# A per-image FFT-filter block on eight cores: x loaded over two queues in pieces of four, two and one chunks, with W1, W2 and the second copy of x behind it

## The chip, the cores and the metric

The kernel runs on all 8 cores of one Trainium2 chip. Each core takes one image of the batch and the cores exchange nothing. The metric is the device time in microseconds (us) of the slowest core; lower is better. A profile is one execution, recorded on its slowest core, which is core 2 here.

## The reference

Per image of 64 channels x 256 x 256, in float32: a normalisation over pairs of channels, two 1x1 convolutions with a GELU between them, a filter on 4x4 patches by FFT, and the residual.

```python
def _L0_conv_ref(x, w1, b1, w2, b2, cweight):
    P = 4
    h = jnp.einsum('bchw,oc->bohw', x, w1) + b1[None, :, None, None]     # 64 -> 256 channels
    h = jax.nn.gelu(h, approximate=False)
    y = jnp.einsum('bchw,oc->bohw', h, w2) + b2[None, :, None, None]     # 256 -> 64
    b, c, H, W = y.shape
    y = y.reshape(b, c, H // P, P, W // P, P).transpose(0, 2, 4, 3, 5, 1)
    yf = jnp.fft.rfft2(y.astype(jnp.float32), axes=(3, 4), norm='ortho')
    yf = yf * (cweight[..., 0] + 1j * cweight[..., 1])
    y = jnp.fft.irfft2(yf, s=(P, P), axes=(3, 4), norm='ortho')
    return y.transpose(0, 5, 1, 3, 2, 4).reshape(b, c, H, W).astype(x.dtype)

def _gn(v, G=32, eps=1e-5):           # mean and variance over 2 channels x 256 x 256
    g = v.reshape(B_, G, C_ // G, H_, W_)
    m, s = mean(g, (2, 3, 4)), var(g, (2, 3, 4))
    return ((g - m) / jnp.sqrt(s + eps)).reshape(v.shape)

x = x + _L0_conv_ref(_gn(x), w1, b1, w2, b2, cweight)
```

## The kernel before

The host lays each image out twice. `x` is 128 partitions x 64 chunks x 512 elements, one row of 64 x 2 KB per partition; `xo` holds the same values in the order of the output, in 32 parts of 128 x 1024. `smalls` packs every small input, 697 columns on 128 partitions: W1 (256), W2 (256), the biases b1 and b2, `sel`, the filter weights `cw` and the tables `alpha` and `beta`.

The kernel has a load phase and a main phase. In the **load phase** SyncE (SP) issues `x` in 18 pieces, 15 of four chunks and then 2, 1 and 1 (`PIECES`), in order. At most four are in flight (`IN_FLIGHT`): piece n+4 is issued once piece n has landed. ScalarE's queue (ACT) loads `smalls` whole as its first act. VectorE (DVE) takes statistics of each chunk as its piece lands (bn_stats, L336), and at chunks 32, 48 and 56 (`MARKS`) condenses what it has so far to one triple (L280 to L291). After the last chunk it merges what is left, exchanges it between the partitions of a group (L296 to L302), writes `nmean` and `var`, GpSimd (POOL) makes `rstd`, and DVE folds it into W1 (`w1scaled`, L345 and L346) and begins to subtract the mean from the chunks (L309). Meanwhile POOL, TensorE (PE) and ACT build the filter taps `wconv` from `cw`, `alpha`, `beta` and `sel` (L219, L423, L259). PE keeps itself busy with idle products (L428): two for each of the last 24 chunks, as its statistics are counted, two after each of two later steps, and five behind `nmean` and the first centred chunks. Then it begins the first real product.

In the **main phase** PE runs, for each couple of chunks, W1 in four steps (`mm1`, L381), ACT the GELU (L232), PE W2 (`mm2`, L394), ACT a copy with the bias (L242), DVE a block transpose into `image` (L315), and after each eight chunks PE convolves four parts (L417), DVE adds the part of `xo` (L323) and SP stores it. The order on every engine is the order of the code; each wait is written out.

The first four parts of `xo` are issued by SP right behind the last piece of `x`, without a wait:

```python
for piece in range(IN_FLIGHT, len(LOADS)):
    sp.wait_ge(x_in[piece % IN_FLIGHT], 16 * (piece // IN_FLIGHT))
    load(piece)
for n in range(GROUPS):
    load_sums(n)
```

Here `PARTS` is the list of the widths of what `smalls` holds, in its order.

Of the kernel before, what the change touches and what calls it, by code (L numbers as in the profile page):

```python
# [12 lines left out]
B, C, H, W, HID = 8, 64, 256, 256, 256  # L13
CORES = B
PATCH = 4
POS = PATCH * PATCH
EPS = 1e-5
P = 128
SETS = HID // C
NI = 2  # L20
# [4 lines left out]
CH, CL = C // SQ, SQ  # L25
# [10 lines left out]
STAT = 6  # L36
FREQS = PATCH * (PATCH // 2 + 1) * 2 * 2
SEL = CH * 2
PARTS = (HID, SETS * C, SETS, 1, SEL, CL, P, POS)
TRIPLE = 3  # L40
HALF_CHUNK = STAT // TRIPLE
MARKS = (32, 48, 56)

PIECES = [4] * 15 + [2, 1, 1]
LOADS = [(sum(PIECES[:n]), chunks) for n, chunks in enumerate(PIECES)]
PACED = 24
IDLE = 2
# [6 lines left out]
LAG = 2  # L54
Y_IN_Z = (1, 3)
KEPT = 4
IN_FLIGHT = 4


def filter_tables():  # L60
# [25 lines left out]
def program(nc, x, xo, smalls, out):  # L86
    ctx = ExitStack()
    with ctx:  # L88
        def sb(name, shape, dt=F32):
            return ctx.enter_context(nc.sbuf_tensor(name, shape, dt))  # L90
# [4 lines left out]
        def sem(name):  # L95
            return ctx.enter_context(nc.semaphore(name))


        image = sb("image", [P, CHUNKS, CW])
# [6 lines left out]
        wconv = sb("wconv", [P, CL, C])  # L106
        small = sb("small", [P, sum(PARTS)])

# [10 lines left out]
        spare = sb("spare", [P, 1])  # L119

        ends = [sum(PARTS[:n + 1]) for n in range(len(PARTS))]
        w1, w2, b1, b2, sel, cw, alpha, beta = (small[:, e - n:e] for e, n in zip(ends, PARTS))
        w2 = w2.rearrange("p (s c) -> p s c", s=SETS)
        cw, alpha, beta = (t[0:CH * FREQS] for t in (cw, alpha, beta))

# [1 line left out]
        yps = ps("yps", [P, TWO, CW])  # L127
        zps = ps("zps", [P, NI, CW])

        small_in = sem("small_in")  # L130
        x_in = [sem(f"x_in{n}") for n in range(IN_FLIGHT)]
        xo_in = [sem(f"xo_in{n}") for n in range(SUMS)]
        x_out = [sem(f"x_out{n}") for n in range(SUMS)]
# [14 lines left out]
        transposed = sem("transposed")  # L148
        z_ready = sem("z_ready")
        z_added = sem("z_added")  # L150

        def turned(c):

            return image[:, c].rearrange("p (l b) -> p b l", b=BLK)
# [4 lines left out]
        def h_of(u):  # L159

            return zps[:] if u == LAG else hps[:, (u if u < LAG else u - 1) % 2]

        def y_of(j):
            return zps[:] if j in Y_IN_Z else yps[:]
# [5 lines left out]
        def sum_of(n):  # L170

            b, g = divmod(n, GROUPS)
            first = (b - 2) * BATCH + g * EVERY
            return image[:, first:first + EVERY] if b >= 2 else sums[:, g]
# [3 lines left out]
        @block.sync  # L178
        def _(sp):
            def load(piece):  # L180
                first, chunks = LOADS[piece]
                of = slice(first, first + chunks)
                sp.dma_start(image[:, of], x[:, of]).then_inc(x_in[piece % IN_FLIGHT], 16)  # L183

            def load_sums(n):
                sp.dma_start(sum_of(n), xo[:, n]).then_inc(xo_in[n % SUMS], 16)

            for piece in range(IN_FLIGHT):
                load(piece)
            for piece in range(IN_FLIGHT, len(LOADS)):  # L190

                sp.wait_ge(x_in[piece % IN_FLIGHT], 16 * (piece // IN_FLIGHT))
                load(piece)
            for n in range(GROUPS):
                load_sums(n)
            for n in range(LAST):

                sp.wait_ge(z_added, n + 1)
                sp.dma_start(out[:, n], sum_of(n)).then_inc(x_out[n % SUMS], 16)
                if 1 <= n <= GROUPS:  # L200

                    sp.wait_ge(x_out[n - 1], 16)
                    load_sums(n - 1 + GROUPS)
                if n % GROUPS == GROUPS - 1:
                    for m in range(n + GROUPS + 1, min(n + 2 * GROUPS, LAST) + 1):
                        load_sums(m)
            for i in range(NI):

                sp.wait_ge(z_added, LAST + 1 + i)
                sp.dma_start(out[:, LAST, i], sum_of(LAST)[:, i]).then_inc(x_out[LAST % SUMS], 16)  # L210
            for k in range(SUMS):

                sp.wait_ge(x_out[k], 16 * ((LAST + 1) // SUMS + (NI - 1 if k == LAST % SUMS else 0)))

        @block.gpsimd
        def _(pool):

            pool.wait_ge(small_in, 16)
            nc.gpsimd.tensor_tensor(scaled[:], cw.unsqueeze(2).broadcast_to([CH * FREQS, CL, POS]),  # L219
                                    beta.unsqueeze(1).broadcast_to([CH * FREQS, CL, POS]),  # L220
                                    ALU.mult).then_inc(scaled_ready, 1)

            pool.wait_ge(nhalf_ready, 1)
            pool.wait_ge(var_ready, 1)
            nc.gpsimd.tensor_tensor(rstd[:], var[:], nhalf[:], ALU.pow).then_inc(rstd_ready, 1)

        @block.scalar
        def _(act):
            def gelu(u):

                act.wait_ge(mm1_done, u + 1)
                nc.scalar.activation(hid[:, u % KEPT], h_of(u), ACT.Gelu,  # L232
                                     bias=b1[:, u % SETS:u % SETS + 1]).then_inc(gelu_done, 1)

            def copy_y(j):

                act.wait_ge(mm2_done, j + 1)
                if j >= 2:

                    act.wait_ge(transposed, TWO * (j - 1))  # L240
                if j < COUPLES - 1:
                    nc.scalar.activation(ysb[:, j % 2], y_of(j), ACT.Identity,  # L242
                                         bias=b2[:, 0:1]).then_inc(ycopied, TWO)
                else:
                    for a in range(TWO):
                        nc.scalar.activation(ysb[:, j % 2, a], yps[:, a], ACT.Identity,  # L246
                                             bias=b2[:, 0:1]).then_inc(ycopied, 1)

            act.dma_start(small[:], smalls).then_inc(small_in, 16)

            act.wait_ge(nhalf_ready, 1)
            nc.scalar.activation(spare[:], nhalf[:], ACT.Gelu)

            act.wait_ge(small_in, 16)
            act.wait_ge(taps_ready, 1)
            taps = zps[:, 0].rearrange("p (l o) -> p l o", o=POS)
            places = wconv[:].rearrange("p l (a o q) -> p a q l o", a=CH, o=POS)
            for n in range(SEL):
                last = nc.scalar.activation(places[:, n // 2, n % 2], taps, ACT.Copy, scale=sel[:, n:n + 1])  # L259
            last.then_inc(wconv_ready, 1)  # L260

            for u in range(LAG):
                gelu(u)
            for u in range(LAG, COUPLES * SETS + LAG):
                if u < COUPLES * SETS:
                    gelu(u)
                j, s = divmod(u - LAG, SETS)
                if s == SETS - 1:
                    copy_y(j)

        @block.vector
        def _(dve):
# [57 lines left out]
            for piece, (first, chunks) in enumerate(LOADS):  # L330
                if first in MARKS:
                    condense(max((0, *(m for m in MARKS if m < first))), first)

                dve.wait_ge(x_in[piece % IN_FLIGHT], 16 * (piece // IN_FLIGHT + 1))
                for c in range(first, first + chunks):
# [6 lines left out]
            centre(0)  # L342

            dve.wait_ge(rstd_ready, 1)
            V.tensor_scalar(w1scaled[:, 0:C], w1[:, 0:C], rstd[:], None, ALU.mult).then_inc(w1_scaled, 1)  # L345
            V.tensor_scalar(w1scaled[:, C:], w1[:, C:], rstd[:], None, ALU.mult).then_inc(w1_scaled, 1)  # L346
            for j in range(1, AHEAD):
                centre(j)
            for j in range(COUPLES):
                n = j - BATCH // TWO - 1  # L350
# [9 lines left out]
        def _(pe):  # L360
# [9 lines left out]
            def mm1(u):  # L370
                j, s = divmod(u, SETS)
                if s == 0:
                    pe.wait_ge(centred, TWO * (j + 1))
                if u < 2:
                    pe.wait_ge(w1_scaled, u + 1)
                if u > LAG:

                    pe.wait_ge(gelu_done, u - (2 if u <= 2 * LAG else 1))
                h = h_of(u)
                for a, i, _, own, there in tiles():  # L380
                    last = T.matmul(h[there, i], w1scaled[own, s * C:(s + 1) * C], image[own, TWO * j + a],  # L381
                                    start=True, stop=True)
                last.then_inc(mm1_done, 1)
# [34 lines left out]
                                        wconv[i * C:(i + 1) * C, l], channel(b, l, i), start=True, stop=True)  # L418
                last.then_inc(z_ready, 1)

            pe.wait_ge(small_in, 16)
            pe.wait_ge(scaled_ready, 1)
            T.matmul(zps[:, 0], alpha, scaled[:].rearrange("p l o -> p (l o)"),  # L423
                     start=True, stop=True).then_inc(taps_ready, 1)
# [1 line left out]
            def idle(products):  # L426
                for _ in range(products):
                    T.matmul(hps[:, 0, 0, 0:P], wconv[:, 0:2].rearrange("p l c -> p (l c)"),  # L428
                             wconv[:, 2:4].rearrange("p l c -> p (l c)"), start=True, stop=True)
# [13 lines left out]
            for c in range(TWO):  # L443

                pe.wait_ge(centred, c + 1)
                idle(IDLE_CENTRED)
            for u in range(LAG):
                mm1(u)
            for u in range(LAG, COUPLES * SETS + LAG):
# [4 lines left out]
                n = j - BATCH // TWO  # L454
# [52 lines left out]
```

## Time and profile before

| | us |
|---|---|
| time, three runs | 322.39, 322.68, 364.16 (median 322.68) |
| the profiled execution | 322.38 |
| its span on core 2, the slowest core | 320.6 |
| spans of the eight cores in it | 318.1 to 320.6 |
| around the span | 1.8 |
| first real product on PE | at 62.99 |

The span runs from the first to the last instruction of a core. The third run is one in which the cores of a die were slowed; it is not compared with.

### The profile page before, as it was taken

How to read it: one execution, taken by the hardware profiler on the slowest of the kernel's cores; microseconds unless marked ns; L12 is line 12 of the kernel's file. 1: busy time of each engine (PE TensorE's matmuls, PEld its weight loads, DVE VectorE, ACT ScalarE, POOL GpSimd, SP SyncE). 2: the span in 40 equal slices, each digit the busy share in tenths (PEclk: the TensorE clock that was granted, in tenths of full speed). 3: DMA queues.
4: the chain of work that ended last, by engine and by line, in shares of the span. 5: the costliest groups of instructions: out<-in, count | busy, mean ns of one | idle time of the engine just before them, and what ended most of it. 6: DMA issues, size and time to landing. Idle time of an engine off the chain costs nothing.

```text
span 320.6 us, 7061 instructions; the slowest of 8 cores (318.1 to 320.6 us)
## 1 busy us (share of the span) xinstructions
PE 267.9 (84%) x3188; PEld 130.9 (41%) x3188; DVE 164.8 (51%) x249; ACT 178.4 (56%) x167; POOL 2.1 (1%) x6
## 2 busy tenths in 40 slices
PE   0200067999999999999999999999999999999970
PEld 0000066733334444444444444444444444444450
DVE  0677979803444444444444444444455555555463
ACT  1200000088786677777667777777766777766720
POOL 0100000100000000000000000000000000000000
PEclk9999999999999999999999999999999999999998
DMA  7999999800000144893184129313911481157136
GB/s 161 310 338 337 328 342 288 293 7 0 2 0 2 67 147 134 198 319 118 75 206 190 68 70 257 135 67 93 290 79 67 111 285 67 65 126 272 67 129 265
DMA packets 12126, 51.14 MB, mean 160 GB/s; under 512 B 1344, under 2 KB 1344, under 8 KB 10176
## 3 DMA queue, kind: packets, MB, share of 16 engines
q1 hardware_dynamic: 11952, 50.34, 48.9%
q10 hardware_dynamic: 144, 0.36, 0.6%
q8 instruction: 25, 0.41, 0.5%
q14 instruction: 5, 0.04, 0.1%
HBM read 33.91 MB, written 16.78 MB: 158 GB/s over the span
## 4 chain that ended last, share of the span: by engine, by line
PE 78%; DMA 17%; DVE 2%; issue 1%; SPq 0%; ACT 0%; DVEq 0%
PE hps L381 34%; PE yps L394 32%; DMA image<-x 17%; PE zps L417 7%; PE zps L394 2%; PE hps L428 2%; DVE image L323 1%; DVE image L315 1%; SPq L183 0%; PE hps L417 0%; PE zps L381 0%; DVE stats L336 0%; ACT ysb L246 0%; DVEq L88 0%; DVE image L326 0%
## 5 line engine op out<-in xcount | busy, mean ns | idle before, releaser
L232 ACT ACTIVATE hid<-hps,small 128x1024 f32<-128x1024 f32 x127 | 141.4, 1114 | 115.8 <-PE hps L381 115.8
L381 PE MATMUL hps<-image,w1scaled 64*64 64x512 f32 x1016 | 134.4, 589 | 0.0
L315 DVE STREAM_TRANSPOSE image<-ysb 128x512 f32<-128x512 f32 x64 | 62.4, 1045 | 131.9 <-ACT ysb L242 129.5
L394 PE MATMUL yps<-hid,small 64*64 64x512 f32 x960 | 127.0, 589 | 0.0
L394 PEld LDWEIGHTS yps<-hid,small 64*64 64x64 f32 x960 | 39.7, 133 | 63.5 <-issue 62.3
L381 PEld LDWEIGHTS hps<-image,w1scaled 64*64 64x64 f32 x1016 | 42.3, 133 | 50.7 <-issue 50.6
L336 DVE BATCH_NORM_STATS2 stats<-image 128x6 f32<-128x512 f32 x64 | 39.4, 680 | 16.1 <-DMA image<-x 16.1
L428 PE MATMUL hps<-wconv 128*128 128x128 f32 x114 | 17.6, 309 | 31.8 <-DVE stats L336 31.8
L417 PEld LDWEIGHTS zps<-image,wconv 64*64 64x64 f32 x928 | 29.3, 133 | 14.1 <-issue 14.1
L242 ACT ACTIVATE ysb<-yps,small 128x1024 f32<-128x1024 f32 x29 | 32.1, 1106 | 0.1
L417 PE MATMUL zps<-image,wconv 64*64 64x128 f32 x928 | 31.3, 269 | 0.0
L428 PEld LDWEIGHTS hps<-wconv 128*128 128x128 f32 x114 | 15.6, 207 | 35.1 <-issue 30.6
L309 DVE TENSOR_SCALAR image<-image,nmean 128x512 f32<-128x512 f32 x64 | 26.8, 458 | 0.0
L323 DVE TENSOR_TENSOR image<-zps,image 128x1024 f32<-128x1024 f32 x20 | 23.8, 1192 | 0.0
L423 PE MATMUL zps<-scaled,small 96*128 96x512 f32 x2 | 2.0, 1128 | 11.7 <-POOL scaled L219 11.7
L323 DVE TENSOR_TENSOR sums<-zps,sums 128x1024 f32<-128x1024 f32 x8 | 9.6, 1195 | 0.0
L259 ACT ACTIVATE wconv<-zps,small 128x512 f32<-128x512 f32 x4 | 2.4, 690 | 11.2 <-PE zps L423 11.2
L394 PE MATMUL zps<-hid,small 64*64 64x512 f32 x64 | 8.3, 589 | 0.0
L423 PEld LDWEIGHTS zps<-scaled,small 96*128 96x128 f32 x2 | 0.5, 314 | 11.7 <-issue 11.7
L394 PEld LDWEIGHTS zps<-hid,small 64*64 64x64 f32 x64 | 2.4, 133 | 4.4 <-issue 4.4
L417 PE MATMUL hps<-image,wconv 64*64 64x128 f32 x64 | 2.0, 272 | 1.9 <-DVE image L315 1.9
L417 PEld LDWEIGHTS hps<-image,wconv 64*64 64x64 f32 x64 | 1.8, 133 | 2.2 <-issue 2.2
(34 smaller groups left out, 21.8 us busy)
## 6 DMA issues: line engine op xcount, KB each, us to landing
image<-x SPq DMA_DIRECT2D x15, 1024.0 KB, 12.6
image<-xo SPq DMA_DIRECT2D x24, 512.0 KB, 9.7
out<-image SPq DMA_DIRECT2D x23, 512.0 KB, 3.9
sums<-xo SPq DMA_DIRECT2D x8, 512.0 KB, 9.4
out<-sums SPq DMA_DIRECT2D x8, 512.0 KB, 3.7
image<-x SPq DMA_DIRECT2D x1, 512.0 KB, 12.5
image<-x SPq DMA_DIRECT2D x2, 256.0 KB, 8.9
out<-image SPq DMA_DIRECT2D x2, 256.0 KB, 4.2
```

Of the source, the lines that this page charges most:

```text
L232: nc.scalar.activation(hid[:, u % KEPT], h_of(u), ACT.Gelu, bias=b1[:, u % SETS:u % SETS + 1]).then_inc(gelu_done, 1)
L242: nc.scalar.activation(ysb[:, j % 2], y_of(j), ACT.Identity, bias=b2[:, 0:1]).then_inc(ycopied, TWO)
L259: last = nc.scalar.activation(places[:, n // 2, n % 2], taps, ACT.Copy, scale=sel[:, n:n + 1])
L309: V.tensor_scalar(image[:, c], image[:, c], nmean[:], None, ALU.add).then_inc(centred, 1)
L315: V.transpose(turned(TWO * j + a), ysb[:, j % 2, a]).then_inc(transposed, 1)
L323: V.tensor_tensor(part, z_of(n), part, ALU.add).then_inc(z_added, 1)
L336: done = V.bn_stats(stats[:, HALF_CHUNK * c:HALF_CHUNK * (c + 1)], image[:, c])
L381: last = T.matmul(h[there, i], w1scaled[own, s * C:(s + 1) * C], image[own, TWO * j + a], start=True, stop=True)
L394: last = T.matmul(y[own, h], w2[there, s], hid[there, u % KEPT, i], start=s == 0, stop=s == SETS - 1)
L417: last = T.matmul(z[h * C:(h + 1) * C, i, m * N:(m + 1) * N], wconv[i * C:(i + 1) * C, l], channel(b, l, i), start=True, stop=True)
L423: T.matmul(zps[:, 0], alpha, scaled[:].rearrange("p l o -> p (l o)"), start=True, stop=True).then_inc(taps_ready, 1)
L428: T.matmul(hps[:, 0, 0, 0:P], wconv[:, 0:2].rearrange("p l c -> p (l c)"), wconv[:, 2:4].rearrange("p l c -> p (l c)"), start=True, stop=True)
```

## The change

x comes in 26 pieces, eight of four chunks, fourteen of two and four of one. Even pieces are issued by SP and odd ones by ACT; on each queue four may be in flight, since `IN_FLIGHT` is 8 and piece n+8 waits for piece n. `smalls` is reordered and loaded in two DMAs on ACT's queue: the 185 columns that the biases and the taps need, behind ACT's first piece (semaphore `few_in`), and W1 and W2, 512 columns, behind ACT's last piece (`weights_in`). DVE waits for `weights_in` ahead of `w1scaled`, PE ahead of its first real product. SP waits until the last two pieces of x have landed before it issues the first four parts of xo.

```diff
-PARTS = (HID, SETS * C, SETS, 1, SEL, CL, P, POS)
+PARTS = (SETS, 1, SEL, CL, P, POS, HID, SETS * C)
+FEW = sum(PARTS[:-2])
-PIECES = [4] * 15 + [2, 1, 1]
+PIECES = [4] * 8 + [2] * 14 + [1] * 4
-IN_FLIGHT = 4
+IN_FLIGHT = 8
+QUEUES = 2
...
-            for piece in range(IN_FLIGHT):
+            for piece in range(0, len(LOADS), QUEUES):
+                if piece >= IN_FLIGHT:
+                    sp.wait_ge(x_in[piece % IN_FLIGHT], 16 * (piece // IN_FLIGHT))
                 load(piece)
-            for piece in range(IN_FLIGHT, len(LOADS)):
-                sp.wait_ge(x_in[piece % IN_FLIGHT], 16 * (piece // IN_FLIGHT))
-                load(piece)
+            for piece in range(len(LOADS) - QUEUES, len(LOADS)):
+                sp.wait_ge(x_in[piece % IN_FLIGHT], 16 * (piece // IN_FLIGHT + 1))
             for n in range(GROUPS):
                 load_sums(n)
...
-            act.dma_start(small[:], smalls).then_inc(small_in, 16)
+            def load(piece):
+                if piece >= IN_FLIGHT:
+                    act.wait_ge(x_in[piece % IN_FLIGHT], 16 * (piece // IN_FLIGHT))
+                of = piece_of(piece)
+                act.dma_start(image[:, of], x[:, of]).then_inc(x_in[piece % IN_FLIGHT], 16)
+
+            load(1)
+            act.dma_start(small[:, :FEW], smalls[:, :FEW]).then_inc(few_in, 16)
+            for piece in range(1 + QUEUES, IN_FLIGHT, QUEUES):
+                load(piece)
             act.wait_ge(nhalf_ready, 1)
             nc.scalar.activation(spare[:], nhalf[:], ACT.Gelu)
+            for piece in range(IN_FLIGHT + 1, IN_FLIGHT + 1 + QUEUES, QUEUES):
+                load(piece)
-            act.wait_ge(small_in, 16)
+            act.wait_ge(few_in, 16)
             act.wait_ge(taps_ready, 1)
...
             last.then_inc(wconv_ready, 1)
+            for piece in range(IN_FLIGHT + 1 + QUEUES, len(LOADS), QUEUES):
+                load(piece)
+            act.dma_start(small[:, FEW:], smalls[:, FEW:]).then_inc(weights_in, 16)
...
             dve.wait_ge(rstd_ready, 1)
+            dve.wait_ge(weights_in, 16)
...
+            pe.wait_ge(weights_in, 16)
             for u in range(LAG):
                 mm1(u)
```

On POOL and PE the wait for `small_in` becomes one for `few_in`.

SP's queue at the end of the load, before (`x_in0` to `x_in3` are the semaphores of the pieces; 128x1024 is a piece of two chunks):

```order
L183 DMA image<-x 128x2048 [waits x_in2]
L183 DMA image<-x 128x1024 [waits x_in3]
L183 DMA image<-x 128x512 [waits x_in0]
L183 DMA image<-x 128x512 [waits x_in1]
L186 DMA sums<-xo 128x1024 x4
```

The same place after:

```order
L189 DMA image<-x 128x1024 [waits x_in4]
L189 DMA image<-x 128x512 [waits x_in6]
L189 DMA image<-x 128x512 [waits x_in0]
L192 DMA sums<-xo 128x1024 [waits x_in1,x_in0]
L192 DMA sums<-xo 128x1024 x3
```

The first part of xo has gained a wait for the last two pieces of x; the three behind it stand in its queue.

ACT's queue from the start of the program to the first GELU, before:

```order
L249 DMA small<-smalls 128x697
L252 ACT_TABLE_LOAD
L252 ACTIVATE spare<-nhalf 128x1 [waits nhalf_ready]
L259 ACTIVATE wconv<-zps,small 128x32x16 [waits taps_ready,small_in]
L259 ACTIVATE wconv<-zps,small 128x32x16 x3
```

The same place after (the six rows left out are pieces too, five of 128x1024 and one of 128x512, each with its wait):

```order
L261 DMA image<-x 128x2048
L264 DMA small<-smalls 128x185
L261 DMA image<-x 128x2048 x3
L269 ACT_TABLE_LOAD
L269 ACTIVATE spare<-nhalf 128x1 [waits nhalf_ready]
L261 DMA image<-x 128x1024 [waits x_in1]
L279 ACTIVATE wconv<-zps,small 128x32x16 [waits taps_ready,few_in]
L279 ACTIVATE wconv<-zps,small 128x32x16 x3
L261 DMA image<-x 128x1024 [waits x_in3]
...
L261 DMA image<-x 128x512 [waits x_in1]
L283 DMA small<-smalls 128x512
```

ACT's thirteen pieces stand around its own work on the taps, and W1 and W2 are last. DVE's order is the same but for the number of waits in the statistics and the added wait on `weights_in` ahead of `w1scaled`.

## Rows read from the trace of the kernel before

**Rows 1.** The page: the span, and the chain that ended last.

```profile
span 320.6 us, 7061 instructions; the slowest of 8 cores (318.1 to 320.6 us)
...
PE 78%; DMA 17%; DVE 2%; issue 1%; SPq 0%; ACT 0%; DVEq 0%
```

**Rows 2.** The chain in order of time, to 65 us: start, us, what.

```profile
44.86 12.48 DMA image<-x
...
57.37 0.70 DVE stats L336
...
58.11 4.95 PE hps L428 x34
63.06 1.88 PE hps L381 x16
```

**Rows 3.** Stretches of the load: busy time by engine, clock, DMA share, GB/s.

```profile
2.00:5.00 3.00, 0.00 (x0) 0.00 (x0) 0.00 (x0) 0.67 (x2) 0.00 (x0) 1.00 0.91 246
5.00:7.00 2.00, 0.00 (x0) 0.00 (x0) 0.00 (x0) 0.00 (x0) 0.00 (x0) 1.00 1.01 150
7.00:10.00 3.00, 0.00 (x0) 0.00 (x0) 0.23 (x1) 0.00 (x0) 0.00 (x0) 1.00 0.98 284
10.00:14.00 4.00, 2.05 (x2) 0.50 (x2) 2.82 (x5) 0.17 (x1) 1.08 (x1) 1.00 0.96 293
14.00:20.00 6.00, 0.00 (x0) 0.00 (x0) 4.79 (x9) 2.26 (x4) 0.00 (x0) 1.00 1.01 345
20.00:30.00 10.00, 0.00 (x0) 0.00 (x0) 7.85 (x14) 0.00 (x0) 0.00 (x0) 1.00 1.00 333
30.00:40.00 10.00, 0.00 (x0) 0.00 (x0) 9.19 (x18) 0.00 (x0) 0.00 (x0) 1.00 1.01 334
40.00:52.00 12.00, 7.85 (x49) 7.34 (x50) 9.95 (x20) 0.00 (x0) 0.00 (x0) 1.00 1.00 338
52.00:53.00 1.00, 1.00 (x9) 0.86 (x8) 1.00 (x3) 0.00 (x0) 0.00 (x0) 1.00 0.97 295
53.00:54.00 1.00, 1.00 (x8) 0.93 (x8) 0.90 (x2) 0.00 (x0) 0.00 (x0) 1.00 1.03 205
54.00:55.00 1.00, 0.28 (x3) 0.09 (x1) 0.64 (x4) 0.00 (x0) 0.00 (x0) 1.00 0.89 170
55.00:56.00 1.00, 0.68 (x5) 0.61 (x5) 1.00 (x3) 0.00 (x0) 0.00 (x0) 1.00 0.94 285
56.00:58.00 2.00, 1.81 (x13) 1.48 (x12) 1.68 (x4) 0.00 (x0) 0.00 (x0) 1.00 1.02 327
```

**Rows 4.** Line 183 from 51.0 us, the last piece of x: its issue.

```profile
L183 SPq DMA_DIRECT2D image<-x x1: 328/328/328, 51.0 to 51.0; - x1
...
DMA to landing us min/median/max: 7.6/7.6/7.6
```

**Rows 5.** Issues in the first microsecond and around 45 us: KB each, us to landing.

```profile
image<-x SPq DMA_DIRECT2D x1, 1024.0 KB, 9.0
small<-smalls ACTq DMA_DIRECT2D x1, 348.5 KB, 9.6
...
image<-x SPq DMA_DIRECT2D x1, 512.0 KB, 12.5
```

**Rows 6.** Timeline: start, us, engine, line, operation, names [idle before <-releaser].

```profile
13.84 2.43 ACT L259 ACTIVATE wconv<-zps,small 128x512 f32<-128x512 f32 x4 [11.16 <-PE zps L423]
...
51.41 3.59 SPq L186 DMA_DIRECT2D sums<-xo  x4
53.61 0.38 DVE L280 BATCH_NORM_AGGREGATE early<-stats 128x2 f32<-128x51 f32 x1
...
57.37 2.47 DVE L336 BATCH_NORM_STATS2 stats<-image 128x6 f32<-128x512 f32 x4 [0.32 <-DMA image<-x]
...
62.59 0.25 DVE L345 TENSOR_SCALAR w1scaled<-small,rstd 128x64 f32<-128x64 f32 x1
...
102.42 1.20 DVE L323 TENSOR_TENSOR sums<-zps,sums 128x1024 f32<-128x1024 f32 x1
```

**Rows 7.** The statistics as a group: count, busy us, mean ns, idle before.

```profile
L336 DVE BATCH_NORM_STATS2 stats<-image 128x6 f32<-128x512 f32 x64 | 39.4, 680 | 16.1 <-DMA image<-x 16.1
```

More of the change, by code:

```diff
@@ L121, in program @@
         ends = [sum(PARTS[:n + 1]) for n in range(len(PARTS))]
-        w1, w2, b1, b2, sel, cw, alpha, beta = (small[:, e - n:e] for e, n in zip(ends, PARTS))
+        b1, b2, sel, cw, alpha, beta, w1, w2 = (small[:, e - n:e] for e, n in zip(ends, PARTS))
         w2 = w2.rearrange("p (s c) -> p s c", s=SETS)
@@ L128, in program @@
         zps = ps("zps", [P, NI, CW])
-        small_in = sem("small_in")
+        few_in = sem("few_in")
+        weights_in = sem("weights_in")
         x_in = [sem(f"x_in{n}") for n in range(IN_FLIGHT)]
@@ L150, in program, with piece_of @@
         z_added = sem("z_added")
+        def piece_of(piece):
+            first, chunks = LOADS[piece]
+            return slice(first, first + chunks)
         def turned(c):
@@ L180, in load @@
             def load(piece):
-                first, chunks = LOADS[piece]
-                of = slice(first, first + chunks)
+                of = piece_of(piece)
                 sp.dma_start(image[:, of], x[:, of]).then_inc(x_in[piece % IN_FLIGHT], 16)
@@ L216, in _ @@
         def _(pool):
-            pool.wait_ge(small_in, 16)
+            pool.wait_ge(few_in, 16)
             nc.gpsimd.tensor_tensor(scaled[:], cw.unsqueeze(2).broadcast_to([CH * FREQS, CL, POS]),
@@ L247, in copy_y @@
                                              bias=b2[:, 0:1]).then_inc(ycopied, 1)
-            act.dma_start(small[:], smalls).then_inc(small_in, 16)
+            def load(piece):
+                if piece >= IN_FLIGHT:
+                    act.wait_ge(x_in[piece % IN_FLIGHT], 16 * (piece // IN_FLIGHT))
+                of = piece_of(piece)
+                act.dma_start(image[:, of], x[:, of]).then_inc(x_in[piece % IN_FLIGHT], 16)
[3 more added lines that the diff above has]
+                load(piece)
             act.wait_ge(nhalf_ready, 1)
             nc.scalar.activation(spare[:], nhalf[:], ACT.Gelu)
-            act.wait_ge(small_in, 16)
+            for piece in range(IN_FLIGHT + 1, IN_FLIGHT + 1 + QUEUES, QUEUES):
+                load(piece)
+            act.wait_ge(few_in, 16)
             act.wait_ge(taps_ready, 1)
@@ L419, in convolve @@
                 last.then_inc(z_ready, 1)
-            pe.wait_ge(small_in, 16)
+            pe.wait_ge(few_in, 16)
             pe.wait_ge(scaled_ready, 1)
@@ L470 @@
     small = [
-        np.concatenate([w1t] * NI),
-        np.concatenate([np.asarray(L0_conv_w2).T.reshape(SETS, C, C).transpose(1, 0, 2).reshape(C, SETS * C)] * NI),
         np.concatenate([np.asarray(L0_conv_b1).reshape(SETS, C).T] * NI),
@@ L478 @@
         betas,
+        np.concatenate([w1t] * NI),
+        np.concatenate([np.asarray(L0_conv_w2).T.reshape(SETS, C, C).transpose(1, 0, 2).reshape(C, SETS * C)] * NI),
     ]
```

## The prediction

> **What bounds the kernel now.** I read the page's chain first, then the chain in order of time, then the load phase in stretches of GB/s. The chain is 78% PE and 17% DMA [rows 1]. In order of time these two do not mix: up to 57.34 us it is landings of x, the last of them shown, then bn_stats, then PE's idle products up to 63.06, and from there real products [rows 2]. So the main phase, from 63.0 to 320.6 us, is 257.6 us of PE's work. The change touches no instruction, tile or order in it. What it can move is the start of that phase, and the whole effect is the time by which the first real product comes earlier or later.
>
> In the load phase DVE is not the limit: its 64 statistics are 39.4 us of work and it waited 16.1 us for pieces of x [rows 7]. The rate of the DMA is the limit. It has three levels [rows 3]: a slow start (246, 150 and 284 GB/s from 2 to 10 us), a plateau of 333 to 345 GB/s from 14 to 52 us, and a dip at 52 to 56 us (295, 205, 170, 285). The reader is to see that the DMA engines show as busy in the dip as in the plateau (0.89 to 1.03): they were not out of work; their packets took longer.
>
> The end goes like this. The last piece of x is issued at 51.04 us and lands 7.6 us later, at 58.64 [rows 4]. DVE had begun its last four chunks at 57.37, when the piece of two landed, and ends them at 59.84 [rows 6], 1.2 us after the last landing. From there to the first product at 63.0 are 3.15 us of merging, `rstd`, `w1scaled` and idle products; the change leaves these as they are, as long as W1 is there.
>
> **The change part by part.**
>
> *W1 and W2 behind x.* The DMA of all the small inputs moves 348.5 KB and is issued at the same moment as the first piece [rows 5]. 512 of its 697 columns, 256 KB or 0.262 MB, now come after x. At the plateau's 335 GB/s these are 0.78 us, at the rate of 5 to 7 us (150) 1.7 us, and nothing if the start is slow for another reason than bytes. I take 0.8, the plateau, since x as a whole is paced by it.
>
> *xo behind x.* Four parts of xo, 2.1 MB, were issued from 51.4 us, with x still landing until 58.6 [rows 6]. By 58 us the stretches add up to 17.47 MB (rate times length over the rows from 2 to 58 us), and x with the small inputs is 17.13 MB. So at most 0.33 MB of xo had gone ahead of the end of x, worth 0.33/335 = 1.0 us at most, and nothing if they used engines that had no x left. I take 0.4. The cover for loading xo later: its first use is the add at 102.4 us [rows 6], and 2.1 MB at 335 GB/s need 6.3 us from about 56. Behind SP's new wait stand only these parts and the stores, which wait for the same add. Cost nothing.
>
> *The dip.* From 52 to 56 us 0.96 MB moved where the plateau moves 1.35 MB: 0.39 MB, or 1.2 us, were lost. The dip begins when the only piece of two chunks, issued near 45 us, is landing: it lands 12.5 us after its issue [rows 5], and the chain shows it at 57.34 [rows 2]. Its rows are 4 KB per partition where the pieces before have 8 KB. The trace does not show whether the small rows did this, the step from one size to another, or the first parts of xo beside it. In the changed kernel fourteen pieces have such rows, but two at a time are being read, one from each queue, and neighbours: together these are the same 8 KB of each partition's row as one old piece. I take it that they run at the plateau and that the dip goes: -1.2. The other end, every piece of two like this one, is the first rival. If the dip only moves, this term is 0.
>
> *Two queues, more in flight.* I count nothing for it. In the plateau the engines are 1.00 busy [rows 3] with one queue, so a second has nothing to fill. At the start, eight pieces of four are in flight instead of four. Pieces 0 and 1 now share the engines and land together, at about the time of the old second piece less what the weights free, some 12 us. DVE begins 2.3 us later than before and loses nothing, since it needs 2.47 us for four chunks [rows 6] and the plateau brings four in 3.1.
>
> *ACT's queue.* Its pieces from the eleventh on stand behind its four copies of the taps, which ended at 16.27 us [rows 6] and may end 2 us later, since `few_in` now lands behind a piece of x. By then pieces 4 to 9 are in flight, over 4 MB or 12 us of transfer, so the queue does not run dry. The first to need the taps are the idle products behind chunk 40, when five eighths of x have landed, some 20 us later.
>
> *The tail.* The last four pieces are of one chunk and land in pairs. After the last landing DVE has one or two chunks left, 0.7 to 1.3 us, where it had 1.2. The condensing at chunk 56, the merge of 0.38 us at 53.61 [rows 6] and three small operations, I estimate at 0.8 us, and the last eight chunks leave DVE 6.2 - 4.9 = 1.3 us to make it up. I add 0.1.
>
> *The added waits.* `w1scaled` began at 62.59 and will want W1 near 60.3. W1 and W2 are issued behind ACT's last piece, some microseconds before x ends, and are 0.8 us of transfer, up to twice that beside xo: 58 us. About 2 us of cover remain; behind this wait on DVE stand the next centred chunks, and PE waits for it.
>
> The sum for the last landing: 58.64 - 0.8 - 0.4 - 1.2 = 56.2 us, and the first product at 63.0 - 2.4 + 0.1 = 60.7. Against the profiled execution, 322.38 us, that is **320.1 us**; the two undisturbed times of before, 322.39 and 322.68, are close enough to it that I use the same number for the median.
>
> **The rivals.**
>
> *Small rows are slow (slower).* If rows of 4 KB run at the mean of the dip, (295+205+170+285)/4 = 239 GB/s, whatever stands beside them, then the second half of x, 8.39 MB, takes 35.1 us instead of 25.0: +10.1. The weights and xo give 1.2 back, and the old dip's 1.2 is gone since it is counted in the rate. So 322.4 + 10.1 - 2.4 = 330.1 us. It decides from the rate at which 8.39 MB take 27.4 us, 306 GB/s: below it the change loses. For it: the dip itself, at full DMA share. Against it: it came as the last pieces of x and the first of xo met, and from 56 to 58 us pieces with yet smaller rows and parts of xo with 4 KB rows ran at 327 GB/s [rows 3].
> The Trainium skill (DMA: Bandwidth & Descriptors, Latency and other measured facts) reports copies that slow down when each partition's row lies a large power of two from the next, and takes channels hit in step as the likely reason; its pitches begin at 512 KiB and those of x are 128 KiB (64 chunks of 2 KB), so no run here shows that it holds. [...]
>
> *More bandwidth (faster).* With two streams the slow start could go, since more pieces are open at once: from 2 to 10 us 1.89 MB moved where the plateau moves 2.70, so up to 2.4 us. And the plateau could be 345 GB/s (its best stretch) instead of its mean of 336 over 40 us: 1.1 us. Together 316.6 us. For it: the start speeds up as the pieces in flight get further apart. Against it: full DMA share at every level.
> The Trainium skill (DMA: Bandwidth & Descriptors, Issuing engines are not separate DMA queues) says that DMAs from several engines run on the same 16 DMA engines and that a second issuer saves only issuing time. By that rule this rival gets nothing; the DMA share of 1.00 under one queue agrees.
>
> *The load is what it was.* The start is not slow because of bytes, xo took only idle engines, and the dip moves to the last single chunks. Then only part of one term is left, 0.4 us: 322.0 us.
>
> *W1 comes late.* If the 2.1 MB of xo pass the weights, these land 2.36 MB/335 = 7.0 us after x, at 63.2 instead of being wanted at 60.3: +2.9, so 323.0 us. Against it: they are issued earlier than xo.
>
> **How the numbers follow.** The forecast has 0.58 (319.2 to 321.0 as its terms vary), the faster rival 0.15 (316.2 to 319, seldom all of it), the unchanged load 0.15 (321 to 322.8), W1 late 0.04, small rows 0.08 (323 to 331). The range from 317.3 to 322.8 leaves out some 5% below and 14% above. A measurement of this kernel tells about 2% from no change, 6.5 us. Faster than that needs all of the faster rival and more, 0.04; slower needs most of the small-rows rival, 0.05; the rest, 0.91, is within.
>
> **What would show it.** In the changed profile: the start of the first real product near 60.7 us and the same 257.6 us behind it; the last wait of the statistics for x ending near 56 to 56.5; GB/s from 30 to 56 us at 330 to 345 without a dip (below 306 is the first rival); a start from 2 to 10 us not much above 236 GB/s on average (far above is the second); no idle time ahead of `w1scaled` put down to the small inputs; the issue of xo near 56 us. I am wrong if the main phase itself changes length, since no term here touches it.

## The result, and the profile after

The changed kernel takes 322.82 us (median), the kernel before 322.53: a ratio of 1.0018, 95% interval 1.001 to 1.0026. Forecast were 320.1 us and a range of 317.3 to 322.8. By the ratio the time is 0.6 us longer (0.3 to 0.8) where 2.3 us shorter were expected: the forecast was wrong in its size and its sign, and the time lies just above its range. The ratios here leave out, as the two medians do not, the runs in which part of the chip was slowed in the main phase; where that left no time, the load phase of a profile is read.

The profiled execution of the changed kernel took 322.77 us with a span of 320.9 on core 2, again the slowest. Its first real product starts at 63.42 where it was 62.99, and the 257.5 us behind it are the 257.6 of before. So the whole difference lies in the load phase, as assumed. The page shows the same division as [rows 1]:

```profile
span 320.9 us, 7072 instructions; the slowest of 8 cores (318.8 to 320.9 us)
...
PE 79%; DMA 16%; DVE 2%; issue 1%; DVEq 0%; ACTq 0%; ACT 0%
```

The stretches of the load, as in [rows 3] (last column GB/s):

```profile
2.00:5.00 3.00, 0.00 (x0) 0.00 (x0) 0.00 (x0) 1.01 (x1) 0.00 (x0) 1.00 0.91 270
5.00:7.00 2.00, 0.00 (x0) 0.00 (x0) 0.00 (x0) 0.47 (x2) 0.00 (x0) 1.00 0.95 193
7.00:10.00 3.00, 0.00 (x0) 0.00 (x0) 0.00 (x0) 0.00 (x0) 0.00 (x0) 1.00 0.99 268
...
30.00:40.00 10.00, 0.00 (x0) 0.00 (x0) 7.46 (x16) 0.00 (x0) 0.00 (x0) 1.00 1.00 319
40.00:52.00 12.00, 7.62 (x43) 7.58 (x44) 11.40 (x23) 0.00 (x0) 0.00 (x0) 1.00 1.00 327
52.00:53.00 1.00, 1.00 (x9) 0.86 (x8) 1.00 (x3) 0.00 (x0) 0.00 (x0) 1.00 1.05 299
53.00:54.00 1.00, 1.00 (x8) 0.86 (x8) 0.94 (x2) 0.00 (x0) 0.00 (x0) 1.00 0.93 270
54.00:55.00 1.00, 0.95 (x8) 0.76 (x7) 0.91 (x3) 0.00 (x0) 0.00 (x0) 1.00 0.83 289
55.00:56.00 1.00, 0.48 (x4) 0.28 (x3) 0.89 (x5) 0.00 (x0) 0.00 (x0) 1.00 0.79 305
```

The dip at 53 us is shallower (270 to 305 instead of 170 to 295), but the two stretches ahead of it lost 15 and 11 GB/s. The last piece of x, issued by ACT, answers to [rows 4]:

```profile
L261 ACTq DMA_DIRECT2D image<-x x1: 335/335/335, 49.7 to 49.7; - x1
...
DMA to landing us min/median/max: 7.5/7.5/7.5
```

It lands at 57.2, 1.4 us earlier than before, not the 2.4 forecast. And even these 1.4 us do not arrive: the timeline of DVE and of the queues (as in [rows 6]) shows who ends the load now.

```profile
27.80 4.84 DVE L359 BATCH_NORM_STATS2 stats<-image 128x6 f32<-128x512 f32 x8 [0.55 <-DMA image<-x]
35.00 2.47 DVE L359 BATCH_NORM_STATS2 stats<-image 128x6 f32<-128x512 f32 x4 [2.36 <-DMA image<-x]
...
38.80 9.58 DVE L359 BATCH_NORM_STATS2 stats<-image 128x6 f32<-128x512 f32 x16
...
49.71 5.00 DVE L359 BATCH_NORM_STATS2 stats<-image 128x6 f32<-128x512 f32 x8
50.10 0.46 ACTq L283 DMA_DIRECT2D small<-smalls  x1
...
55.42 4.83 DVE L359 BATCH_NORM_STATS2 stats<-image 128x6 f32<-128x512 f32 x8
...
57.32 2.15 SPq L192 DMA_DIRECT2D sums<-xo  x4
```

After the wait of 2.36 us at 35.00, no row of DVE names a wait for x again. From there DVE has 36 chunks and three condensings to do, 25.25 us, and ends at 60.25, 3.0 us behind the last landing. Before, it was 1.2 behind. The other seven cores show the same: DVE ends 2.0 to 2.9 us behind the last landing (1.0 to 1.3 before), and only cores 3 and 7 name further waits, of 0.3 us each, between 45 and 53 us. The piece with the same chunk, 28, had come at 32.24 before:

```profile
32.24 2.47 DVE L336 BATCH_NORM_STATS2 stats<-image 128x6 f32<-128x512 f32 x4 [0.62 <-DMA image<-x]
```

From 32.24 the same 25.25 us would have ended at 57.5, ahead of the landings, and x decided (59.84). From 35.00 they end at 60.25, and DVE decides. Why did that piece, number 7 and the fourth on ACT's queue, land at 35.0? The pieces of four by queue, their issues and times to landing:

```profile
L261 ACTq DMA_DIRECT2D image<-x x2: 551/889/1227, 2.1 to 3.4; - x2
...
DMA to landing us min/median/max: 25.6/28.6/31.6
```

```profile
L189 SPq DMA_DIRECT2D image<-x x2: 424/823/1222, 1.7 to 2.1; - x2
...
DMA to landing us min/median/max: 20.5/23.0/25.5
```

ACT's pieces 5 and 7 land at 27.7 and 35.0, SP's 4 and 6 at 22.2 and 27.6. Piece 5 comes with 6, not with 4, and 7 comes after 6 by a whole turn: ACT's queue is one piece back, and DVE takes the pieces in order. Ahead of piece 3 that queue holds the 185 columns, 92.5 KB, but 128 rows like a piece of x. They were issued at 1.2 us and landed 14.4 us later, at 15.6, together with SP's piece 2 (15.5):

```profile
L264 ACTq DMA_DIRECT2D small<-smalls x1: 455/455/455, 1.2 to 1.2; - x1
...
DMA to landing us min/median/max: 14.4/14.4/14.4
```

### The profile page after: what moved, and what is told of

The parts are those of the page before. It is cut to its first block, busy times and chain, and to the rows that moved or that the text cites. A ratio compares the mean times of both kernels' runs of the same rounds, so it can differ in the third digit from the quotient of the medians.

```text
span 320.9 us, 7072 instructions; the slowest of 8 cores (318.8 to 320.9 us)
## 1 busy us (share of the span) xinstructions
PE 268.7 (84%) x3188; PEld 124.3 (39%) x3188; DVE 163.7 (51%) x249; ACT 178.5 (56%) x167; POOL 2.2 (1%) x6
## 4 chain that ended last, share of the span: by engine, by line
PE 79%; DMA 16%; DVE 2%; issue 1%; DVEq 0%; ACTq 0%; ACT 0%
PE hps L405 34%; PE yps L418 32%; DMA image<-x 16%; PE zps L441 7%; PE hps L452 2%; PE zps L418 2%; DVE image L346 1%; DVE image L338 1%; DVE stats L359 0%; PE hps L441 0%; PE zps L405 0%; ACT ysb L253 0%; DVEq L90 0%; DVE image L349 0%; DVEq L302 0%
## 5 line engine op out<-in xcount | busy, mean ns | idle before, releaser
L405 PE MATMUL hps<-image,w1scaled 64*64 64x512 f32 x1016 | 132.3, 589 | 0.0
L418 PE MATMUL yps<-hid,small 64*64 64x512 f32 x960 | 124.8, 589 | 0.0
L418 PEld LDWEIGHTS yps<-hid,small 64*64 64x64 f32 x960 | 36.5, 133 | 66.7 <-issue 65.5
L405 PEld LDWEIGHTS hps<-image,w1scaled 64*64 64x64 f32 x1016 | 38.5, 133 | 54.0 <-issue 53.9
L359 DVE BATCH_NORM_STATS2 stats<-image 128x6 f32<-128x512 f32 x64 | 38.7, 677 | 17.2 <-DMA image<-x 17.2
L452 PE MATMUL hps<-wconv 128*128 128x128 f32 x114 | 18.4, 324 | 26.1 <-DVE stats L359 26.1
L441 PEld LDWEIGHTS zps<-image,wconv 64*64 64x64 f32 x928 | 28.1, 133 | 15.2 <-issue 15.2
L452 PEld LDWEIGHTS hps<-wconv 128*128 128x128 f32 x114 | 16.7, 223 | 29.2 <-issue 26.9
```

Source lines behind the costliest of these rows:

```text
L359: done = V.bn_stats(stats[:, HALF_CHUNK * c:HALF_CHUNK * (c + 1)], image[:, c])
L418: last = T.matmul(y[own, h], w2[there, s], hid[there, u % KEPT, i], start=s == 0, stop=s == SETS - 1)
L441: last = T.matmul(z[h * C:(h + 1) * C, i, m * N:(m + 1) * N], wconv[i * C:(i + 1) * C, l], channel(b, l, i), start=True, stop=True)
```

## The experiments

Two theories stood against each other: DVE, made late by a late piece 7, ends the load; or the landings of x do, and the narrow pieces slowed them.

**Less work for DVE.** The transfers are unchanged.

```diff
-                    done = V.bn_stats(stats[...], image[:, c])
+                    cols = CW // 2 if 24 <= c < 60 else CW
+                    done = V.bn_stats(stats[...], image[:, c, 0:cols])
```

> The changed kernel, with the statistics of chunks 24 to 59 taken over 256 of their 512 columns: the variance and mean come from less of x, and VectorE has about 10 us less work in the load phase. The transfers are the same. Theory 'VectorE ends the load': in the changed kernel the last piece of x landed near 57.2 us but the statistics ended at 60.28, without a wait for x from 35.0 us on; with less work they end within 1.3 us of the last landing, near 58.4, and the first real product comes near 61.5 instead of 63.4: about 320.9 us, 2 us less than the changed kernel. Rival 'the landing of x ends the load': the statistics still end near 60.3 and the time stays at 322.8.

Measured: ratio 0.9992 (0.9978 to 1.0007) to the kernel before. On the slowest core the first product came at 62.34, 1.1 us earlier than in the changed kernel; its last piece landed at 57.8 (issued at 50.5, 7.3 us) and the statistics ended 1.4 us later, not 3.0:

```profile
54.98 0.74 DVE L360 BATCH_NORM_STATS2 stats<-image 128x6 f32<-128x256 f32 x2
55.97 3.21 DVE L360 BATCH_NORM_STATS2 stats<-image 128x6 f32<-128x256 f32 x6 [0.25 <-DMA image<-x]
```

DVE waits for x again right up to the end. That it was DVE's lateness holds; the gain was 0.8 us of time instead of 2. On the slowest core x landed 0.5 us later than in the changed kernel (57.77 against 57.24); in the median of the cores the first product came 0.9 us earlier (61.4 against 62.3).

**The small inputs on another queue.** One DMA moves, nothing else.

```diff
 gpsimd:
+            nc.gpsimd.dma_start(small[:, :FEW], smalls[:, :FEW]).then_inc(few_in, 16)
             pool.wait_ge(few_in, 16)
 scalar:
             load(1)
-            act.dma_start(small[:, :FEW], smalls[:, :FEW]).then_inc(few_in, 16)
```

> The changed kernel, with the 185 columns of small inputs issued on GpSimd's queue instead of behind the first piece on ScalarE's. Theory 'the small rows in ScalarE's queue hold it one piece back': in the changed kernel piece 3 landed with piece 4 and piece 7 with piece 8, and VectorE, which takes the pieces in order, waited 2.4 us for piece 7 at 35.0. Without them each odd piece lands with the even one ahead of it, piece 7 near 32.5, that wait goes, and the statistics end 0.4 to 1.0 us earlier: 321.9 to 322.5 us. Rival 'ScalarE's queue is slow in itself': piece 7 still lands with piece 8 and the time stays at 322.8.

It gave no time to compare; in the profile piece 7 landed with piece 6 between 30 and 31.5 us on every core. So it was repeated:

> The changed kernel with the 185 columns on GpSimd's queue once more, for an undisturbed time. Theory 'ScalarE's queue was one piece back': the slowest core's first real product at 62.0 instead of 63.4, as its first profile showed: 321.5 us, ratio to the kernel before 0.997. Rival 'that queue is slow in itself': ratio 1.002, as the changed kernel.

Measured: ratio 0.9975 (0.9963 to 0.9987), 0.8 us faster than before and 1.4 us faster than the changed kernel. On its slowest core pieces 6 and 7 arrive as one run of eight chunks, and the last four wait for x again:

```profile
30.11 4.84 DVE L359 BATCH_NORM_STATS2 stats<-image 128x6 f32<-128x512 f32 x8 [0.89 <-DMA image<-x]
...
55.73 2.57 DVE L359 BATCH_NORM_STATS2 stats<-image 128x6 f32<-128x512 f32 x4 [0.49 <-DMA image<-x]
57.27 2.74 SPq L192 DMA_DIRECT2D sums<-xo  x4
```

The x of this kernel lands when it did in the changed one (median of the cores 56.9 and 56.8 us), so the 1.4 us are DVE's distance behind the landing alone: 1.3 us in the median of the cores, 2.5 in the changed kernel. DVE is not free of it, though. On the other seven cores it names no wait for x after 31.2 us and still ends the load, 1.1 to 1.5 us behind.

**The small inputs ahead of ACT's first piece.** The same two lines, in the other order.

> The changed kernel with the 185 columns issued ahead of ScalarE's first piece instead of behind it. Theory 'each short row takes a turn on the DMA engines, as a row of 8 KB does': the columns have as many rows as a piece, so ScalarE's queue is one piece back from the first: piece 1 lands with piece 2, near 15 us, and piece 7 still with piece 8, near 34; the first real product stays at 62.4 to 63.4 on the slowest core, 322.5 to 322.9 us. Rival 'the columns are small and cost only their bytes (95 KB, 0.3 us)': piece 1 lands with piece 0 near 12, piece 7 with piece 6 near 31.5, and the time is 321.5, as with GpSimd's queue.

Measured: ratio 1.0024 (1.0008 to 1.0039), as the changed kernel. ACT's piece 1 now lands 14.4 us after its issue at 1.2, with SP's piece 2 (14.3 us after 1.2), and piece 7 still with piece 8 (34.2 and 34.0); 92.5 KB put the queue back by the turn of a megabyte:

```profile
L261 ACTq DMA_DIRECT2D image<-x x1: 462/462/462, 1.2 to 1.2; - x1
...
DMA to landing us min/median/max: 14.4/14.4/14.4
```

The Trainium skill (DMA: Bandwidth & Descriptors, Queues, rings and completion order) has each DMA engine take turns between the queues, packet by packet. These landings agree: 128 rows of 740 bytes held their queue as long as 128 rows of 8 KB. The single turns are not in the trace, so that a turn goes by the row is inferred from the landings.

**Pieces of two throughout,** with the small inputs on GpSimd's queue:

```diff
-PIECES = [4] * 8 + [2] * 14 + [1] * 4
+PIECES = [2] * 30 + [1] * 4
```

> As the kernel with the small inputs on GpSimd's queue, and x in 30 pieces of two chunks and four of one, in place of eight of four first; ScalarE issues two more pieces ahead of its work on the taps. Theory 'pairs of large pieces feed VectorE in bursts': a pair of pieces now brings four chunks, as one piece did before the change; VectorE starts near 8 us instead of 11.5, is not behind at chunk 32, and the statistics end about 1.2 us after the last landing, near 58.5; the first real product at 61.7, 321.1 us. Rival 'narrow rows are slow': the rate falls from 333-345 to 320 GB/s or less over the whole load, the last landing comes at 58 to 60 us, and the time is 322 to 324.

Measured: one time, 321.61 us. DVE was near the landings to the end (last wait at 57.07 on the slowest core), but x landed there at 58.5; the median of the cores is 57.3. There is no burst, as the theory has it, and the landing is later, as the rival has it, but not for the rival's reason. From 20 to 40 us pieces of two alone, on two queues, run at the plateau; they lose a little from 40 us and most from 52 to 56 (266, 156, 197 and 234 GB/s):

```profile
20.00:30.00 10.00, 0.00 (x0) 0.00 (x0) 8.20 (x15) 0.00 (x0) 0.00 (x0) 1.00 1.01 338
30.00:40.00 10.00, 0.00 (x0) 0.00 (x0) 8.97 (x17) 0.00 (x0) 0.00 (x0) 1.00 1.01 335
40.00:52.00 12.00, 9.12 (x56) 8.34 (x56) 9.99 (x20) 0.00 (x0) 0.00 (x0) 1.00 1.00 325
```

**One queue.** All pieces on SP, sized as before and four in flight; W1 and W2 behind x, then xo after x has landed. ACT issues only the 185 columns; the lines for that are left out here.

```diff
-            for piece in range(0, len(LOADS), QUEUES):
+            for piece in range(len(LOADS)):
                 if piece >= IN_FLIGHT: ...
                 load(piece)
+            sp.dma_start(small[:, FEW:], smalls[:, FEW:]).then_inc(weights_in, 16)
```

> The kernel before in its pieces and its one queue (SP, four in flight), with W1 and W2 loaded behind the last piece of x on the same queue and the first xo issued once x has landed; only the 185 columns of small inputs come first, on ScalarE's queue. Theory: moving the bytes behind x is worth its 0.8 us and up to 0.4 more; the last landing at 57.4 and, as VectorE is 1.2 us behind it, the first real product at 61.7: 321.2 us. Rival 'the load is what it was' (the start and the dip at 53 us are not a matter of bytes): the first product stays at 62.6 to 63.0, 322.1 to 322.5 us.

> The one-queue kernel once more (pieces of the kernel before, W1, W2 and xo behind x), for an undisturbed time. Theory: the bytes moved behind x bring the first real product forward by 0.7 us on the slowest core, as its first profile showed (62.3 against 63.0): 321.8 us, ratio 0.998. Rival 'the load is what it was': ratio 1.000.

Neither gave a time to compare. In the two profiles the first product came at 60.7 to 62.3 and at 60.2 to 61.1 on the eight cores (60.8 to 63.0 before), and the last landing at 56.85 and 56.55 in the median (57.5 before): the second is the earliest start of all kernels here, but the kernel is not timed.

**The same without the wait for x ahead of xo:**

> The one-queue kernel in the pieces of before, W1 and W2 behind x and xo issued at once behind them, without the wait for x. Theory 'bytes ahead of the end of x': W1 and W2 are worth 0.8 us and xo 0.4, so against the kernel before the last landing comes 0.5 to 0.8 us earlier; median over the cores near 56.9 (57.5 before, 56.55 with xo behind too). Rival 'xo is what counted': the median landing stays at 57.4.

Measured: ratio 0.9974 (0.9964 to 0.9984), 0.84 us faster than before, with a median landing of 56.8. W1 and W2 behind x are worth what they were said to be. They bring every landing forward, the first too: DVE's wait for the first piece is 7.5 us in the median of the cores, 8.2 before.

**The kernel before with only that wait:**

> The kernel before with one edit, SP's wait for the last two pieces of x ahead of xo; all small inputs come first, as before. Theory 'bytes ahead of the end of x': xo is worth 0.2 to 0.5 us, a median landing of 57.1 (57.5 before), 322.1 us. Rival 'xo is what counted, not W1 and W2': the median landing near 56.6, 321.5 us.

Measured: ratio 0.9999 (0.9986 to 1.0011), median landing 57.15. On one queue xo behind x moves the landing by the 0.4 us forecast and the time not at all. The trace tells why: on none of the eight cores does DVE name a wait for x after 51.3 us, and it ends 1.2 to 2.2 us behind the last landing where it was 1.0 to 1.3. On the slowest core:

```profile
51.24 2.47 DVE L338 BATCH_NORM_STATS2 stats<-image 128x6 f32<-128x512 f32 x4 [0.17 <-DMA image<-x]
...
54.62 4.84 DVE L338 BATCH_NORM_STATS2 stats<-image 128x6 f32<-128x512 f32 x8
```

An earlier end of x alone finds DVE still at work. Three cores of the kernel before (1, 5 and 7) already name no wait for x after 44.4 us.

**The changed kernel without that wait:**

> The changed kernel without SP's wait for the last two pieces: xo is issued behind SP's last piece. Theory: the wait keeps up to 1 us of xo out of the end of x, but VectorE ends the load 2.4 us behind the landing (median of the cores), so a landing 0.4 to 1 us later changes nothing: first real product as in the changed kernel, 322.6 to 322.9 us. Rival 'the end of x still counts': 0.4 to 1 us later, 323.2 to 323.8.

The expectation missed and its rival had the direction, though not the size (1.3 us more than the changed kernel by the ratios, 3 us of landing): 324.18 us, ratio 1.0058 (1.0041 to 1.0075), and a median landing of 59.85 us instead of 56.8. DVE waits for single pieces at the very end (core 7):

```profile
46.84 2.21 SPq L192 DMA_DIRECT2D sums<-xo  x4
...
58.51 1.29 DVE L357 BATCH_NORM_STATS2 stats<-image 128x6 f32<-128x512 f32 x2 [0.51 <-DMA image<-x]
60.46 0.69 DVE L357 BATCH_NORM_STATS2 stats<-image 128x6 f32<-128x512 f32 x1 [0.67 <-DMA image<-x]
```

On one queue xo stands behind all of x. With two, xo on SP's queue stands beside ACT's last piece of x, which was issued at 49.7 in both kernels and took 10.8 us to land where it took 7.5. The wait repairs what the second queue brings.

**Narrow pieces on one queue.** The pieces of the changed kernel on SP alone.

> The changed kernel's pieces (eight of four, fourteen of two, four of one chunk, eight in flight) all on SP's one queue; the 185 columns first on ScalarE's queue, W1 and W2 behind x on SP's, xo when x has landed. Theory 'what counts is how wide a stripe of each row is being read': one queue reads 4 KB of each partition's row at a time, as at the dip before, and the second half of x runs at 170 to 300 GB/s, near 240: the last landing at 62 to 66 us, the first real product at 65 to 69, 326 to 331 us. Rival 'the dip belongs to the end of x or to its first narrow piece': the rate holds at 330, the last landing comes near 57, the first real product near 61.3, 321 us.

Measured: 322.72 us in one run. The rate in the second half was neither 240 nor 330:

```profile
20.00:30.00 10.00, 0.00 (x0) 0.00 (x0) 7.94 (x14) 0.00 (x0) 0.00 (x0) 1.00 1.00 348
30.00:40.00 10.00, 0.00 (x0) 0.00 (x0) 9.06 (x18) 0.00 (x0) 0.00 (x0) 1.00 0.99 300
40.00:52.00 12.00, 9.27 (x53) 8.67 (x54) 9.60 (x18) 0.00 (x0) 0.00 (x0) 1.00 1.01 314
```

That is the slowest core; in the median of the cores the last two rows are 320 and 314. x lands at 57.95 in the median, 1.1 to 1.4 us behind the same kernel in wide pieces.

**No narrow piece at all,** `PIECES = [4] * 16` on one queue.

> One queue, sixteen pieces of four chunks, none narrower; W1, W2 and xo behind x. Theory 'the narrow last pieces make the dip': no stretch below 300 GB/s from 20 us to the last landing, which comes near 55.7 us; VectorE has a whole piece left then, 2.5 us, so the statistics end near 58.2 and the first real product comes near 61.4: 321.0 us. Rival 'the dip belongs to the end of x, whatever its pieces': the rate falls to 200 near 53 us all the same, the last landing at 57, the statistics end at 59.5, the first real product at 62.7, 322.3 us.

Measured: one time, 321.8 us, and a median landing of 55.85, the earliest of all. On the slowest core, whose x landed at 57.0, 52 to 54 us run at 328 and 344 GB/s, and only the last two microseconds fall off:

```profile
52.00:53.00 1.00, 1.00 (x9) 0.86 (x9) 1.00 (x3) 0.00 (x0) 0.00 (x0) 1.00 0.95 328
53.00:54.00 1.00, 0.97 (x8) 0.71 (x6) 0.80 (x6) 0.00 (x0) 0.00 (x0) 1.00 1.12 344
54.00:55.00 1.00, 0.34 (x3) 0.34 (x4) 1.00 (x3) 0.00 (x0) 0.00 (x0) 1.00 0.93 279
```

So without narrow last pieces most of the dip is gone. But they do not make it alone. The kernel before with xo held back ends in the same 2, 1 and 1, and its slowest core runs at 336, 277, 262 and 264 GB/s from 52 to 56 us where it was 295, 205, 170 and 285:

```profile
53.00:54.00 1.00, 1.00 (x9) 0.86 (x8) 0.91 (x3) 0.00 (x0) 0.00 (x0) 1.00 0.89 277
54.00:55.00 1.00, 0.48 (x4) 0.28 (x3) 0.77 (x5) 0.00 (x0) 0.00 (x0) 1.00 1.03 262
```

From the landing of chunks 56 to 59 to the end of x this kernel takes 3.3 us in the median of the cores. Sixteen fours take 3.1. The kernel before, with xo queued behind its narrow pieces, takes 4.0, and the one-queue kernels with W1 and W2 behind them 4.1 to 4.3. Among the one-queue kernels in fours, then, the dip is deep where narrow last pieces and another transfer behind them come together. The queue that is narrow from its middle on has no such dip (302 to 307 GB/s in the median of the cores from 52 to 56 us), with W1 and W2 behind it too, so narrow rows alone are not the cause. What is, is not shown.

What the narrow pieces save DVE at the end, 1.3 us behind the landing (1.2 instead of 2.5), they partly take from the landing (0.6 to 1.0 us): the first product is at 61.5 in the median here, and at 60.9 and 61.2 in the two profiles of the one-queue kernel that ends in 2, 1 and 1.

## Why the prediction was wrong, point by point

- *The main phase is untouched*: right, 257.5 us.
- *W1 and W2 behind x, 0.8 us*: right, 0.84 us by itself on one queue. Their wait was covered as said: they landed at 57.9 (issued at 50.1, 7.8 us later), wanted at 63.0.
- *xo behind x, 0.4 us*: right for the landing on one queue, and nothing in time, since DVE did not wait for that end of x. Its bound was misread: "at most 0.33 MB" is counted to 58 us, while x landed until 58.64, so it is a least; counted to there, at the 327 GB/s of the last row, it is some 0.54 MB or 1.6 us. With two queues the wait is worth 3 us of landing, which were not there to be gained: the second queue makes them necessary.
- *The dip, 1.2 us*: mis-sized. The four microseconds lost 0.18 MB instead of 0.39 against 336 GB/s, a gain of 0.6 us. But from 30 to 52 us, where the narrow pieces begin, 0.28 MB less moved (3190 + 3924 KB against 3340 + 4056), 0.8 us. "I take it that they run at the plateau" was too much by that. Whether their width did it is not settled: pieces of two throughout ran at 338 and 335 GB/s to 40 us and at 325 after it.
- *Two queues bring no bandwidth*: right. From 2 to 10 us the rate was 250 GB/s (236 before). The Trainium skill (DMA: Bandwidth & Descriptors, Issuing engines are not separate DMA queues) has DMAs from several engines share the same 16 DMA engines. That agrees: the best two-queue kernel here (0.9975) and a one-queue kernel (0.9974) are alike.
- *More in flight, ACT's queue and the tail, 0.1 us*: **the step that failed** is that DVE "loses nothing" and ends one or two chunks behind the last landing. The part on ACT's queue asked whether ACT's queue runs dry and what lies on it, not in what order its pieces land beside SP's. "After the last landing DVE has one or two chunks left" is true of the landings, but DVE was 3.0 us behind instead of 0.7 to 1.3. The two sentences on DVE's slack (16.1 us of waits; 2.47 us of work per 3.1 us of transfer) are averages: slack spent waiting at 22 and 35 us cannot be used at 57, and of the 16.1 us 8.86 lay ahead of the first piece (the row is shown below the list). What is left after chunk 28 is 25.25 us of work, whenever that chunk comes.
- The rivals: narrow rows at 239 GB/s did not happen (300 to 338 on the slowest cores from 30 to 52 us), more bandwidth did not, W1 late did not. None of them named DVE as the engine that ends the load.

On the slowest core the first product was forecast at 60.7 and came at 63.4. Of these 2.7 us, 1.0 are the later landing (57.2 instead of 56.2) and 1.7 are DVE's distance behind it, which moving one small DMA to a third queue removed. The row of the first statistics before, with the wait ahead of it:

```profile
9.77 2.47 DVE L336 BATCH_NORM_STATS2 stats<-image 128x6 f32<-128x512 f32 x4 [8.86 <-DMA image<-x]
```

What stays open: why the rate falls with narrow pieces in some stretches (one queue from 30 us, the last pieces of kernels in fours with a transfer behind them) and not in others (two queues from 20 to 40 us).

## What to carry to other kernels

Where a consumer takes pieces in order, two queues must deliver them in that order: a small DMA with as many rows as a large one puts its queue back by a whole turn, so look at which pieces land together, not only at GB/s. When a load is made faster, work out for each piece how much of the consumer's work is left once it lands; the latest of these ends is the end, and an average of slack hides it. An earlier last landing alone gains nothing if the consumer is still at work then; bytes taken from the front bring every landing forward. And what is queued behind a stream on one queue can become its competitor when the stream is split over two.

## What was not expected of the hardware

- A DMA of 92.5 KB in 128 short rows delayed its queue as much as one of 1024 KB in 128 rows of 8 KB, while the other queue was full: piece 1 behind it landed 14.4 us after its issue, with the other queue's second piece.
- Four transfers of 512 KB on the other queue delayed the end of x by 3 us (median landing 59.85 against 56.8), though on one queue they delayed it by 0.4 at most (57.5 against 57.15, and 56.8 against 56.85 and 56.55).
- Rows of 4 KB on one queue ran at 320 and 314 GB/s from 30 to 40 and 40 to 52 us (median of the cores), rows of 8 KB at 329 to 338 in the same stretches; on two queues rows of 4 KB ran at 338 and 335 from 20 to 40 us.
- On one queue, the last four chunks of x in pieces of 2, 1 and 1 took 4.0 us with xo queued behind them and 3.3 with xo held back.
